# Evicting the keys of three quarters of the rows on ScalarE instead of VectorE

**Profile.** How to read it: one execution, slowest core, us unless ns; L and a number is a source line. 1 busy time by engine, 2 the same in 40 slices (tenths; PEclk the granted TensorE clock), 3 DMA queues, 4 the chain that set the end, 5 groups by cost and what they waited for, 6 DMA issues and landing times.

```text
span 781.8 us, 11791 instructions; the slowest of 8 cores (768.5 to 781.8 us)
## 1 busy us (share of the span) xinstructions
PE 619.2 (79%) x3073; PEld 270.0 (35%) x3073; DVE 389.2 (50%) x768; ACT 386.4 (49%) x460; POOL 90.5 (12%) x192
## 2 busy tenths in 40 slices
PE   2984588188977787859989997998999878997865
PEld 2951243033433332324434332333333332332322
DVE  2220475034467476765652266555334664343585
ACT  1211273022337533443669775776777766775042
POOL 4400131001121200200110011000000000000020
PEclk9998699679999978899999998999999998997998
DMA  7999739714476954124640101233320001201102
GB/s 234 323 172 246 143 96 240 201 39 116 121 167 167 279 97 102 22 50 112 127 106 8 21 8 35 89 70 81 95 48 9 8 1 62 88 8 61 55 27 82
DMA packets 39581, 78.46 MB, mean 100 GB/s; under 512 B 14527, under 2 KB 20575, under 8 KB 38112
## 3 DMA queue, kind: packets, MB, share of 16 engines
q0 software_dynamic: 13056, 39.87, 23.3%
q1 hardware_dynamic: 26464, 37.84, 16.8%
HBM read 82.22 MB, written 10.02 MB: 118 GB/s over the span
## 4 chain that ended last, share of the span: by engine, by line
PE 50%; DMA 18%; ACT 11%; DVE 10%; issue 10%; DVEq 1%; POOL 0%; ACTq 0%; SPq 0%; POOLq 0%
PE p_o L648 12%; PE p_f L566 11%; PE p_s L627 7%; ACT sP L1100 7%; DMA dtau<-staub 5%; PE p_f L712 5%; PE p_f L580 5%; PE p_f L666 4%; DMA sden<-rows 3%; DMA wst<-wo 3%; DMA wma<-wma 3%; DMA sE<-dtau 2%; ACT rows L1109 2%; DVE sam L988 2%; DMA x<-x 1%
## 5 line engine op out<-in xcount | busy, mean ns | idle before, releaser
L1100 ACT ACTIVATE sP<-p_s 128x1024 bf16<-128x1024 f32 (+1 forms) x320 | 271.3, 895 | 234.6 <-PE p_s L627 233.1
L648 PE MATMUL p_o<-sP,sV 128*65 128x512 bf16 (+3 forms) x640 | 154.5, 365 | 21.1 <-DVE sP L923 14.8
L923 DVE TENSOR_TENSOR sP<-sP,sE 128x480 bf16<-128x480 bf16 (+2 forms) x152 | 51.4, 360 | 149.2 <-ACT sP L1100 120.4
L566 PE MATMUL p_f<-hT,wqk_s 128*128 128x512 bf16 x368 | 99.1, 406 | 19.1 <-DVE sK L819 7.8
L627 PE MATMUL p_s<-sQ,sK 64*128 64x512 bf16 (+3 forms) x640 | 96.0, 362 | 11.2 <-ACT sP L1100 9.8
L648 PEld LDWEIGHTS p_o<-sP,sV 128*65 128x65 bf16 x640 | 59.1, 113 | 104.6 <-issue 80.2
L580 PE MATMUL p_f<-wv_s,hT 128*128 128x512 bf16 x240 | 63.2, 408 | 17.7 <-ACT hT L1129 11.6
L566 PE MATMUL p_f<-hT,wo_s 128*128 128x512 bf16 x128 | 33.3, 410 | 40.1 <-DVE clm L846 19.6
L712 PE MATMUL p_f<-wf_s,qT 128*128 128x512 bf16 x208 | 55.8, 395 | 5.1 <-DVE qT L1013 3.1
L566 PEld LDWEIGHTS p_f<-hT,wqk_s 128*128 128x128 bf16 x368 | 36.5, 103 | 65.6 <-issue 32.4
L627 PEld LDWEIGHTS p_s<-sQ,sK 64*128 64x128 bf16 x640 | 23.7, 94 | 89.9 <-issue 87.7
(11 more groups left out here) (128 smaller groups left out, 624.3 us busy)
## 6 DMA issues: line engine op xcount, KB each, us to landing
wmb<-wmb POOLq DMA_DIRECT2D x32, 512.0 KB, 8.7
wqk_s<-wqk POOLq DMA_DIRECT2D x40, 256.0 KB, 5.0
wma<-wma POOLq DMA_DIRECT2D x8, 1024.0 KB, 23.5
x<-x SPq DMA_DIRECT2D x15, 512.0 KB, 5.1
out<-x SPq DMA_DIRECT2D x15, 512.0 KB, 2.7
sx<-x SPq DMA_DIRECT2D x11, 512.0 KB, 8.3
wst<-wo SPq DMA_DIRECT2D x8, 512.0 KB, 10.3
srb<-drec SPq DMA_DIRECT2D x31, 128.0 KB
```

Of the source, the lines that this page charges most:

```text
L566: m = e.matmul(pb, wblk[BLOCK_AT[n]][:, 128 * c:128 * (c + 1)], hT(qc)[:, c, :], start=(c == 0), stop=(c == NCH - 1))
L648: m = e.matmul(p_o[0:65, 512 * hb + qoff:512 * (hb + 1)], sV[:, kt, 2 * d + hb, :], sP[:, s % 4, hb, qoff:512], start=(kt == 0), stop=(kt ...
L923: e.tensor_mul(sP[:, s % 4, :, lo:lo + width], sP[:, s % 4, :, lo:lo + width], sE[:, 2 * d:2 * d + 2, skip:skip + width]).then_inc(v_p, 1)
L1100: e.activation(sP[:, s % 4, :, qoff:512], p_s[s % 2][:].rearrange("p (h j) -> p h j", h=2)[:, :, qoff:512], AF.Exp, bias=EXPB, scale=F1).t ...
```

**Timings so far.**

| what | value |
|---|---|
| device time, median of 3 runs | 781.08 us (779.54 to 789.04) |
| profiled execution: time, span of its slowest core | 783.44 us, 781.8 us |
| spans of the 8 cores | 768.5 to 781.8 us |
| PE busy | 619.2 us, 79% |
| DVE busy | 389.2 us, 50% |
| ACT busy | 386.4 us, 49% |
| DMA moved | 78.46 MB |
| chain that ended last, by engine | PE 50%, DMA 18%, ACT 11%, DVE 10%, issue 10% |

**Computes.**

```python
mod = (silu(c) @ wmod).reshape(8, 6, 1, 1024)
sa, ca, ga, sb, cb, gb = mod[:, 0], ..., mod[:, 5]      # ga, gb kept away from 0 by 0.25
h = layernorm(x) * (1 + ca) + sa
q, k, v = h @ Wq.T + bq, h @ Wk.T + bk, h @ Wv.T + bv   # 16 heads
sim = q @ k.T + rel_emb[bucket] * SCALE, causal
x = x + ga * ((softmax(sim) @ v) @ Wo.T + bo)
h = layernorm(x) * (1 + cb) + sb
x = x + gb * (round_to_int8(h) @ ternary(packed_weight).T * weight_scale + bias)
```

**Change tried.** ScalarE evicts the keys of quarters 0 to 2 (24 groups) as an activation (identity) with the bias column; VectorE keeps the 8 groups of quarter 3. A new semaphore `a_k` counts ScalarE's, and `v_k` counts from 0 at quarter 3; all who waited for keys wait for the one that applies. The two waits that guarded reused memory go with the evictions.

```diff
@@ -458,6 +458,7 @@
 
         v_set, a_sil, a_tau, v_m1, v_ht, v_k, v_q, a_v = (
             sem(n) for n in ("v_set", "a_sil", "a_tau", "v_m1", "v_ht", "v_k", "v_q", "a_v"))
+        a_k = sem("a_k")
         v_bn1, v_st1, g_r1, a_z1, a_ht = (sem(n) for n in ("v_bn1", "v_st1", "g_r1", "a_z1", "a_ht"))
         a_p, v_p, o_sum, v_num, v_rec, v_nrm = (sem(n) for n in ("a_p", "v_p", "o_sum", "v_num", "v_rec", "v_nrm"))
         v_mg, v_gat, v_wo, v_un, v_wf, v_bo, v_ca, v_cb, v_one = (
@@ -469,6 +470,13 @@
         def hT(qc):
             return hT1 if qc == 1 else hT0
 
+        def keys_wait(e, qc, d):
+
+            if qc < 3:
+                e.wait_ge(a_k, NTH[("K", qc, d)])
+            else:
+                e.wait_ge(v_k, NTH[("K", qc, d)] - 3 * NP)
+
         def out_wait(e, g):
 
             if g[0] == "T1" and g in HT_BY_V:
@@ -476,7 +484,7 @@
             elif g[0] == "T1":
                 e.wait_ge(a_ht, 4 * (HT_BY_A.index(g) + 1))
             elif g[0] == "K":
-                e.wait_ge(v_k, NTH[g])
+                keys_wait(e, *g[1:])
             elif g[0] == "Q":
                 e.wait_ge(v_q, NTH[g])
             elif g[0] == "V":
@@ -614,7 +622,7 @@
                 if kt == 0:
                     e.wait_ge(v_q, NTH[("Q", qc, d)])
                 if kt % 4 == 0:
-                    e.wait_ge(v_k, NTH[("K", kt // 4, d)])
+                    keys_wait(e, kt // 4, d)
                 if s >= 2:
                     e.wait_ge(a_p, s - 1)
                 else:
@@ -810,12 +818,8 @@
                 e.wait_ge(t_k, NTH[("K", qc, d)])
                 if d == 0:
                     e.wait_ge(l_bkc, 16)
-                    if qc == 2:
-
-                        e.wait_ge(t_mk, 32)
-                    if qc == 3:
-
-                        e.wait_ge(v_wf, 8)
+
+                    e.wait_ge(v_wf, 8)
                 e.tensor_scalar(sK[:, qc, d, :], out_of(("K", qc, d)),
                                 sbkc[:, d:d + 1], None, ALU.add).then_inc(v_k, 1)
 
@@ -1068,7 +1072,7 @@
                     out_columns(of[1])
                 elif of[0] == "T1" and of in HT_BY_V:
                     out_transposes(*of[1:])
-                elif of[0] == "K":
+                elif of[0] == "K" and of[1] == 3:
                     out_keys(*of[1:])
                 elif of[0] == "Q":
                     out_queries(*of[1:])
@@ -1151,6 +1155,16 @@
                     e.wait_ge(v_one, 1)
                 pb = out_of(("V", t, half)).rearrange("p (h c) -> p h c", c=64)
                 e.activation(sV[:, t, 8 * half:8 * half + 8, 0:64], pb, AF.Identity, bias=F0, scale=F1).then_inc(a_v, 1)
+
+            def out_keys(qc, d):
+                e.wait_ge(t_k, NTH[("K", qc, d)])
+                if d == 0:
+                    e.wait_ge(l_bkc, 16)
+                    if qc == 2:
+
+                        e.wait_ge(t_mk, 32)
+                e.activation(sK[:, qc, d, :], out_of(("K", qc, d)), AF.Identity, bias=sbkc[:, d:d + 1],
+                             scale=F1).then_inc(a_k, 1)
 
             def integers(t):
                 e.wait_ge(v_sc, 3 * t + 2)
@@ -1176,6 +1190,8 @@
                     out_integers(item[1][1])
                 elif item[0] == "out" and item[1][0] == "V":
                     out_values(*item[1][1:])
+                elif item[0] == "out" and item[1][0] == "K" and item[1][1] < 3:
+                    out_keys(*item[1][1:])
 
         def gpsimd(e):
             e.dma_start(out=srel[:], in_=rel_d[:]).then_inc(l_rel, 16)
```

**Outcome.** Faster: a run takes 0.81% less time than it did.

With the change the kernel takes 775.65 us (median of 5 runs, 772.29 to 775.81) against 781.08 us; the two medians differ by 5.4 us. Ratios here are taken over all fast runs of both kernels and leave out the slow ones, in which half of the chip showed a lower clock and the time was longer. The ratio is 0.9919, 95% interval 0.9897 to 0.9941, so the change gains 0.8%, some 6 us. The experiments ran on two other chips, called the second and the third; total times are compared only within a chip, as the ratio to the kernel before.

A forecast was written before the change was run, and what follows sets the result against it. The prediction held that no one engine bounds the kernel up to about 460 us, where most moved evictions stand. Its terms, 2 + 4 - 2 = 4 us gained, gave 777 us, range 769 to 786 us.

The forecast's parts named there:

- the long wait: TensorE's 18.9 us wait before products of keys and queries, while VectorE waits for the table's DMA; 2 us gained.
- the short waits: TensorE's other waits, before key-query products, values and the second layer: 7.8 us, perhaps half back, 4 us gained.
- Evictions merely change hands: 24 key evictions: 18 us off VectorE, some 14 us onto ScalarE, which has room; only TensorE's waits for keys count.
- Evictions between two exponentials: On ScalarE, some of the 24 key evictions delay the next scores by a few tenths of a us; 2 us lost.
- The last 320 us: The kernel's end, after the stretch up to about 460 us with most moved evictions; claimed to hardly change.

**Why the prediction was right.**

The forecast was 777 us, 4 us faster; measured were 775.65 us, and 0.8% to 1.0% in two comparisons on two chips. The main cause of the gain is that key evictions no longer wait in VectorE's queue behind its other work at two places where TensorE stands for them; together these places gave 4.5 us. With only quarter 0 moved, steps 16 to 18 (of 320 attention steps) fell from 10.0 to 7.4 us; with only quarter 2 moved, steps 64 to 68 fell from 15.8 to 13.9 us. Both stood the same in two traces of the whole change on two chips. Each of these two quarters alone gave 0.3% (the first not quite clear of noise, 0.9945 to 1.0001). The rest is some 0.3%: on one chip quarters 0 and 2 took 0.9939 of the time before and the whole change 0.9903. These intervals overlap; in the traces the difference lies mostly in the granted clock near the end, where the change touches nothing.

That the forecast came so near is in part luck: the mechanism was right, but of its gains one (2 us of the long wait) is not shown and one (4 us of the short waits) came out smaller, and two that it did not have, both of the clock, made up for them.

- **Evictions merely change hands, so only waits count.** Right: VectorE lost 16.8 us, ScalarE got 16.2 us, and the kernel gained 6. The size per eviction was off: 0.69 us on ScalarE, not the 0.60 of the value eviction, which has no bias column.
- **The long wait of 18.9 us brings only 2 us, since VectorE still stands in the table's DMA.** Right that little remains; the 2 us are not shown. With quarter 0 alone, TensorE was some 20 us ahead at step 2 and less than 1 us at step 14; with the whole change, step 14 came 0.4 and 1.0 us later than before in the two pairs of traces. In the whole change the wait became one of 16.3 us for VectorE's multiplication.
- **Of 7.8 us in short waits, half comes back, 4 us.** Right in kind, and in size partly by luck. TensorE's waits for keys, without the long one, fell from 7.8 to 5.5 us, 2.3 us (a further one of 0.9 us, which the sum left out, went as well). Yet the two places gave 2.6 + 1.9 = 4.5 us. Of the 2.6 us only 0.9 is the shorter wait; 1.7 is the clock, which fell to half on six of eight cores before (mean 0.83 in the stretch) and on none after. In the second place the gain also needs VectorE's lighter load: with 0.7 us of other work put in for each eviction taken away, steps 64 to 68 kept 13.9 us, but steps 60 to 76 were back at 49.1 us (49.8 before, 47.3 with the change). That kernel took 0.999 of the time before; 2.7 us of its loss stand from step 256 to the end (146.8 us against 144.1).
- **Evictions between two exponentials cost 2 us.** At most half of that shows, and only for quarter 1: steps 18 to 40 took 0.6 to 1.0 us more with the change. Quarter 1 alone made the kernel 0.4% slower, some 3 us, and most of that was not located.
- **The last 320 us hardly change.** Wrong, the one step that failed. From step 256 to the end the change took 144.1 us against 145.7, and 144.2 against 147.1 on another chip, though no moved eviction stands there. The forecast counted nothing for the clock. In steps 272 to 280 the same work takes 14.5 us at a mean clock of 0.76 or 13.0 at 0.87; the shorter form was met by all 16 core traces of the change, by 6 of 16 of the kernel before, and by none of 8 with quarters 0 and 2 alone. On two cores of the kernel before, one of each form, TensorE's waits just before and in it were the same.

Two things stay open. What puts a kernel into the one or the other form of the late stretch was not tried. The first 16 steps were 3.5 and 1.3 us shorter in the two pairs of traces; they hold a wait for a 4 KB transfer (24.4 us from its issue in the trace of before, where 2 MB of loads were issued on the same queue in the 7 us ahead of it), and the cores of one run differ there by up to 9 us, so how much of it is the change's was not settled. The stretches are from one profiled execution of each kernel; the ratios are from the timed runs.

**What to carry to other kernels.**

An eviction's price is less its length than the place in the queue that it waits in: look for rows in which TensorE waits for an eviction whose products ended long before it started, and move those, not all of them. Of the keys of three quarters moved here, two quarters gained 0.3% each and one, alone, lost 0.4%. And when an early release is measured, follow the trace past the place, to its end: with the same load put back on the old engine the 1.9 us of the second place were nearly paid back within eight steps (49.1 us against 49.8 before and 47.3 with the change), and 2.7 us more were lost in the last 64 steps and what follows them.

**What the runs showed of the hardware that was not expected.**

- A wait of TensorE of some 2.15 us instead of 1.22 us, after one of 13 to 18 us shortly before, went with a fall of the granted clock to half on six of eight cores; that cost 1.7 us, twice the 0.9 us of the wait. On the other two cores the same waits (2.1 and 2.2 us, after 13.8 and 16.2 us) went without a fall, so their length does not settle it.
- A stretch that the change doesn't touch took 14.5 or 13.0 us (clock 0.76 or 0.87), with the same waits of TensorE on the two cores compared. In two kernels the form was the same on all cores (16 of 16 short, 8 of 8 long); in the others the cores of one run were divided.
